# Five weight-preparation steps moved from the last k/v phase to the Wo stage

## What was changed

The five preparation steps leave k/v phase 3 and run in the Wo stage, after its chunks 1, 3, 5, 7 and 9. The queue of SyncE loads batches 4 and 5 and the first pair of batch 6 with nothing between, waits until TensorE has done its last product with the state in q (`o_ready`, T), and then interleaves preparation with the stage loads of batch 6 and the first pair of batch 7. The buffers keep their place. The waits of ScalarE and VectorE for the preparation stores ahead of q are gone; VectorE now waits for them ahead of z, where it clears `adj` in the same memory.

```diff
--- before.py
+++ after.py
@@ -58,7 +58,7 @@
 TOP = 2
 MOE_TILES = TOP * N // P + EXPERTS
 SLOTS = 3
-KV_PREP, AGG_PREP, Z_PREP, PREPS = 0, T // 2, T // 2 + KC, 4 * EXPERTS
+WO_PREP, AGG_PREP, Z_PREP, PREPS = 0, T // 2, T // 2 + KC, 4 * EXPERTS
 F_PREP = Z_PREP + T
 PLACED = -(-E // P)
 KV_PLACED = 7 * T
@@ -309,7 +309,7 @@
         def prep_bufs(name, at):
             return (put(name + "_in", [P, 2, D], F32, at), put(name + "_out", [P, 2, 2, D], F16, at + 2 * 4 * D))
 
-        kv_bufs = prep_bufs("kv_prep", r_adj)
+        wo_bufs = prep_bufs("wo_prep", r_adj)
         agg_bufs = prep_bufs("agg_prep", r_slot + half_bytes)
         z_bufs = prep_bufs("z_prep", r_late + 2 * 4 * D)
         f_bufs = prep_bufs("f_prep", r_slot)
@@ -477,17 +477,20 @@
                     sp.dma_start(expert_w[2 * s + k], bufs[1][:, k].rearrange("p a d -> p (a d)"))\
                         .then_inc(S[f"block_io{2 + k}"], 16)
 
-            pair_load(4, 0)
-            prep_load(kv_bufs, KV_PREP)
+            batch_load(4)
+            batch_load(5)
+            pair_load(6, 0)
+
+            sp.wait_ge(S["o_ready"], T)
+            prep_load(wo_bufs, WO_PREP)
             for i in range(4):
-                prep_store(kv_bufs, i)
-                prep_load(kv_bufs, i + 1)
-                pair_load(4 + (i + 1) // 4, (i + 1) % 4)
-            prep_store(kv_bufs, 4)
+                prep_store(wo_bufs, i)
+                prep_load(wo_bufs, i + 1)
+                pair_load(6 + (i + 1) // 4, (i + 1) % 4)
+            prep_store(wo_bufs, 4)
             for i in range(1, 4):
-                pair_load(5, i)
-            for batch in range(6, 9):
-                batch_load(batch)
+                pair_load(7, i)
+            batch_load(8)
             pair_load(9, 0)
 
             sp.wait_ge(S["s_ready"], KC)
@@ -1354,8 +1357,6 @@
                         prepare()
                     if conv is not None and j == 0:
                         convert(ph + 1, conv, True)
-                    if ph == 3 and j == 1:
-                        prep(kv_bufs, 0 if conv is None else conv + 1)
 
                 (steps_of if ph == 0 else chunk_loop)(act, kv)
 
@@ -1387,14 +1388,14 @@
                     act.activation(ln_hi[:, :, ds(c * P - 3 * P, P)], lnf[:].rearrange("p (k n) -> p k n", n=P),
                                    ACT.Copy).then_inc(S["lnT_hi"], 1)
 
-            for k in range(2):
-                act.wait_ge(S[f"block_io{2 + k}"], prep_full(AGG_PREP))
             q_loop(act, q_body)
 
             def wo_body(c, j, conv):
                 if conv is not None and j == 0:
                     act.wait_ge(S["wo_ready"], c)
                     convert(6, conv, False)
+                if j == 1:
+                    prep(wo_bufs, 0 if conv is None else conv + 1)
 
             chunk_loop(act, wo_body)
             act.wait_ge(S["wo_ready"], T)
@@ -1861,8 +1860,6 @@
                 if at(0, 1):
                     take_state(3)
 
-            for k in range(2):
-                dve.wait_ge(S[f"block_io{2 + k}"], prep_full(AGG_PREP))
             q_loop(dve, q_body)
 
 
@@ -1933,6 +1932,9 @@
                     .then_inc(S["z_lo"], 1)
 
             def z_body(c, j, conv):
+                if c == 0:
+                    for k in range(2):
+                        dve.wait_ge(S[f"block_io{2 + k}"], prep_full(AGG_PREP))
                 if c < Z_FIRST:
                     for t in range(3 * c, min(T, 3 * c + 3)):
                         m = dve.memset(adj[:, t, :], 0.0)
```

## The computation

```python
xn = layernorm(x)
# mixer: k, v twice (K = 2), state = prod over K, then q @ state, layernorm, Wo
q  = xn + xn @ Wq.T + bq
ks = xn + xn @ Wk[i].T + bk[i];  vs = xn + xn @ Wv[i].T + bv[i]
states = einsum('kbhnd,kbhne->kbhde', norm(silu(ks) + .5), vs)
mix = layernorm(einsum('bhnd,bhde->bhne', norm(silu(q) + .5), prod(states))) @ Wo.T + bo
# SAGE: mean over incoming edges, W_self, W_neigh, relu, twice
x = x + gnn(xn, src, dst) + mix
# experts: top 2 of 8, gelu(y @ w1[e].T + b1[e]) @ w2[e].T + b2[e], weighted
x = x + moe(layernorm(x))
```

## Baseline

| | |
|---|---|
| median of 3 runs | 1792.13 us (1791.32 to 1795.83) |
| the profiled execution: time, span | 1795.83 us, 1794.3 us |
| TensorE (PE) busy | 1663.1 us, 93% |
| VectorE (DVE) busy | 983.1 us, 55% |
| ScalarE (ACT) busy | 513.7 us, 29% |
| GpSimd (POOL) busy | 464.4 us, 26% |
| TensorE's idle time before L822, whole span | 8.9 us, of it 3.6 for DVE wslot (L1533) |
| edge placements by GpSimd, L625 | x157, 174.4 us busy |

### One profiled run, no edit

One profiled execution on the slowest core, in us unless ns is written; L12 is line 12 of the kernel. 1 busy time (PEld: TensorE's weight loads), 2 busy tenths in 40 slices (PEclk: granted clock), 3 DMA queues, 4 the chain that ended last, 5 costly groups with the idle time before them and its releaser, 6 DMA issues.

```text
span 1794.3 us, 26167 instructions
## 1 busy us (share of the span) xinstructions
PE 1663.1 (93%) x9056; PEld 849.7 (47%) x9056; DVE 983.1 (55%) x1940; ACT 513.7 (29%) x671; POOL 464.4 (26%) x424
## 2 busy tenths in 40 slices
PE   7999999999999999999999999999996699999960
PEld 3454444444455544445555554444443355545520
DVE  6666877856667633468784655443435323333328
ACT  4442332323335521033331224311111122222210
POOL 2212111148844447700000000022222122222112
PEclk9999999999999999999999999999997799999985
DMA  6210110134301024301123676746656767687444
GB/s 241 75 48 24 48 47 24 47 129 142 118 28 44 24 87 149 118 30 47 58 86 119 216 256 249 258 160 221 211 210 238 274 203 208 177 290 244 83 106 176
DMA packets 72351, 247.33 MB, mean 138 GB/s; under 512 B 11968, under 2 KB 12224, under 8 KB 72256
## 3 DMA queue, kind: packets, MB, share of 16 engines
q1 hardware_dynamic: 47920, 173.77, 27.1%
q0 software_dynamic: 24336, 72.29, 14.0%
HBM read 166.03 MB, written 79.99 MB: 137 GB/s over the span
## 4 chain that ended last, share of the span: by engine, by line
PE 73%; DVE 7%; POOL 7%; DMA 6%; issue 4%; ACT 2%; DVEq 0%; SPq 0%; ACTq 0%; POOLq 0%
PE ps L822 12%; PE ps L823 12%; PE ps L824 12%; POOL bucket_rows L625 5%; PE ps L1070 5%; PE ps L1217 3%; PE ps L832 2%; PE ps L1218 2%; PE ps L1219 2%; PE ps L1159 2%; PE ps L1158 2%; PE ps L1049 2%; PE ps L1054 2%; PE ps L1233 2%; PE ps L1231 2%
## 5 line engine op out<-in xcount | busy, mean ns | idle before, releaser
L822 PE MATMUL ps<-wslot,act_hi 128*128 128x512 f16 x1280 | 488.8, 382 | 8.9 <-DVE wslot L1533 3.6
L823 PE MATMUL ps<-wslot,act_hi 128*128 128x512 f16 x1280 | 488.7, 382 | 0.0
L824 PE MATMUL ps<-wslot,act_lo 128*128 128x512 f16 x1280 | 488.2, 381 | 0.0
L824 PEld LDWEIGHTS ps<-wslot,act_lo 128*128 128x128 f16 (+1 forms) x1280 | 126.0, 98 | 153.4 <-issue 4.1
L822 PEld LDWEIGHTS ps<-wslot,act_hi 128*128 128x128 f16 (+1 forms) x1280 | 126.0, 98 | 151.1 <-issue 7.0
L823 PEld LDWEIGHTS ps<-wslot,act_hi 128*128 128x128 f16 (+1 forms) x1280 | 125.9, 98 | 140.5 <-issue 3.3
L625 POOL DMA_INDIRECT bucket_rows<-pay,idx x157 | 174.4, 1111 | 51.8 <-issue 45.1
L618 POOL TENSOR_TENSOR nrm<-ssq,half_pow 128x8 f32<-128x8 f32 x40 | 77.2, 1930 | 237.6 <-DVE ssq L1781 237.3
L789 POOL DMA_INDIRECT sums<-yo,sum_i x27 | 42.9, 1590 | 257.2 <-DVE yo L2157 240.9
L1533 DVE SCALAR_TENSOR_TENSOR wslot<-stage,wslot 128x1024 f16<-128x1024 f32 (+1 forms) x72 | 84.9, 1221 | 12.0 <-ACT wslot L1275 11.8
L1275 ACT ACTIVATE wslot<-stage 128x1024 f32 (+1 forms) x72 | 72.0, 1045 | 58.4 <-DMA stage<-in_weights 58.4
(11 more groups left out here) (324 smaller groups left out, 2809.8 us busy)
## 6 DMA issues: line engine op xcount, KB each, us to landing
stage<-in_weights SPq DMA_DIRECT2D x72, 512.0 KB, 4.3
expert_slots<-expert_w SPq DMA_DIRECT2D x8, 4096.0 KB, 18.1
z_prep_in<-in_weights SPq DMA_DIRECT2D x20, 512.0 KB, 5.0
expert_w<-z_prep_out SPq DMA_DIRECT2D x20, 512.0 KB, 2.9
f_prep_in<-in_weights SPq DMA_DIRECT2D x18, 512.0 KB, 9.4
expert_w<-f_prep_out SPq DMA_DIRECT2D x18, 512.0 KB, 5.3
agg_prep_in<-in_weights SPq DMA_DIRECT2D x16, 512.0 KB, 6.6
expert_w<-agg_prep_out SPq DMA_DIRECT2D x16, 512.0 KB, 5.9
```

Of the source, the lines that this page charges most:

```text
L822: pe.matmul(ps[:, b, :], lh, w_at(s, pos, 0, 0, 512), start=(pos == 0), stop=False)
L823: pe.matmul(ps[:, b, :], lh, w_at(s, pos, 1, 0, 512), start=False, stop=False)
L824: m = pe.matmul(ps[:, b, :], ll, w_at(s, pos, 0, 0, 512), start=False, stop=(pos == KC - 1))
```

## Expected

TensorE was taken to bound the time where the change acts, idling only at two borders. Minus 7.1 us at the start of q plus 8.5 us at the Wo stage gave plus 1.4 us: 1793.5 us, range 1785 to 1800.

## Timing with the edit

The edit cost 0.51% of the run time.

The changed kernel takes 1799.51 us (median of 5 runs, 1798.55 to 1802.15) against 1792.06 us for the kernel before in the same session (1786.24 to 1795.83): 7.5 us more by the medians, a ratio of 1.0051 with an interval of 1.0037 to 1.0065. It is slower. The execution profiled has a span of 1800.6 us.

The account below looks back on a forecast made before the run.

Parts of the forecast that it names:

- no measurable change: Whole kernel: the time stays within 0.3% of the kernel before, chance 0.53.
- the sum: Whole kernel: minus 7.1 plus 8.5, or plus 1.4 us, giving 1793.5 us.
- the loss: Wo stage and its border with z: placements, landings and low clock add 8.5 us.
- the gain: Start of the q stage: two TensorE waits and lost clock go, together minus 7.1 us.
- the strongest other way: Wo stage: stores and loads hold up GpSimd 2.5 us per chunk, kernel about 1799 us; slower had chance 0.23.
- both waits of TensorE at the start of q: Start of q: waits for the last weight conversion and for an eviction vanish, minus 1.6 and 2.8 us.
- the clock loss behind the second wait: Start of q: work lost to a granted clock of 0.50, then 0.83, is regained, minus 2.7 us.
- the transfers would cost 1 us on each of three chunks and 1 us on the last input row: Wo stage: added stores and loads delay landings GpSimd waits for, plus 4 us.
- four pairs of VectorE passes: Wo stage, before the last conversion: each preparation pair stretches a GpSimd placement from 0.96 to 1.96 us, 4 us in all.
- the longer stall at z: Border of Wo and z: a longer TensorE stall costs 0.5 us more of low clock.

## Review

### Why the prediction missed

**The outcome.** The forecast was 1793.5 us in a range of 1785 to 1800, with no measurable change as the likeliest case. The kernel took 1799.5 us, slower by 7.5 us. The direction of the sum was right, plus 1.4 us, but the loss was put too low and the gain somewhat too high. The mechanism of the case named as the strongest other way, GpSimd held up for longer by the transfers, is what happened. That its figure of about 1799 us met the result is in part luck: it had GpSimd held up by 2.5 us per chunk, and the measured mean is 1.3 us (7.9 us over six chunks).

**Main cause.** Each preparation step sends 1 MB of stores and 1 MB of loads into the DMA engines while GpSimd's own queue has a 512 KB store, a 512 KB load and six placements under way. The Wo stage was paced by that queue: VectorE's eviction of a chunk waits for the store of two chunks back, and the last weight conversion before z waits for a store and an input row. With the transfers alone put into the old kernel's Wo stage, without any pass, it took 12.0 us more (1802.2 against 1790.2 us). With the changed kernel's placements per chunk cut from six to four, TensorE no longer waited beside the same transfers and passes (busy 100.0 of 100.0 us from 640 to 740, against 87.6) and the kernel took 1783.9 us. The store chain of GpSimd is thus the path by which the loss reaches TensorE.

**Step by step.**

- That both waits of TensorE at the start of q would go: right. The wait for the last conversion (1.6 us) and the one for an eviction behind the last preparation store (2.8 us) are not in the new trace.
- That the clock loss behind the second wait, 2.7 us, would be won back: half right. It was counted as certain from one trace. In four traces that all hold the wait of 2.8 us (the old kernel as it was, with the transfers alone, with the passes alone, and with both), the granted clock fell for 8 us in one, for about 4 us in one and not at all in two. The stretch from the first product of phase 3 to GpSimd's first load in Wo took 256.2, 254.8, 253.4 and 253.1 us in them, and 248.1 us in the changed kernel. The gain is thus 5.0 to 5.3 us, and up to 8.1 us where the clock had fallen. The forecast was 7.1 us. By the totals it is 5.9 us: with the loss alone the kernel was 13.4 us slower than before, with loss and gain 7.5.
- That the transfers would cost 1 us on each of three chunks and 1 us on the last input row, 4 us: this is the step that failed. The term was sized at 4 us; with the transfers alone in the old kernel the stage lengthened by 7.2 us and the kernel by 12.0 us. In the changed kernel the chunks beside a preparation step hold landing waits of 3.1 to 3.5 us where they had none, in all 10.4 us of landing waits against 4.8, and the last input row lands in 8.38 instead of 5.24 us: 5.6 + 3.1 = 8.7 us. The price was taken from a chunk beside 1 MB of stage loads (1.46 us); beside 2 MB of stores and loads the wait was more than twice that. The Trainium skill, "DMA: Bandwidth & Descriptors", section "Issuing engines are not separate DMA queues", says that transfers started by SyncE and by GpSimd run on the same 16 DMA engines and interleave; this case agrees, as a 512 KB store from GpSimd's queue landed in 6.2 us (median) instead of 4.8 while SyncE's queue was fuller.
- That four pairs of VectorE passes would cost 4 x 1.0 us: right in mechanism, and its size depends on what runs beside them. The stretch of a placement from 0.96 to 1.97 us is real. The passes alone, in the old kernel, lengthened the stage by 0.8 us, since GpSimd's landing waits fell from 4.8 to 2.5 us; the whole kernel was 0.18% slower with them (0.06 to 0.29%). Put on top of the transfers they lengthened it by 3.7 us (90.1 against 86.4 us, one trace each), since the landing waits then stayed above 10 us; by the medians it was 1.4 us. The Trainium skill, "SBUF — State Buffer", section "SBUF: two separate sides", describes a port pair shared by VectorE and GpSimd which one holds for a whole instruction while the other waits, for a VectorE instruction with two inputs in SBUF only against a GpSimd instruction that reads SBUF. These passes have two inputs in SBUF, and the stretched placements agree with that rule.
- That the longer stall at z would cost 0.5 us of clock: about 1.0 us in these two traces. From GpSimd's first load the first product of z comes 11.2 us later than before, the end of its first chunk 12.2. Here too the clock is partly chance: in the kernel with the passes alone it stayed full after a wait of 2.8 us at this border, and in the kernel before it fell after 2.0 us.

In the two profiles the parts are: phase 3 starts 1.6 us earlier, 8.1 us of gain, 12.2 us of loss, and 3.8 us lost after the first chunk of z, together 6.3 us between the spans. As an estimate for many executions, where the clock part of the gain comes only in some, 12.2 - 5.0 = 7.2 us, near the measured 7.5. Of the 3.8 us, 1.5 arise between the first chunk of z and the first of the second layer: 336.0 us against 334.5. The old kernel with both parts added took 334.7 us there, the changed kernel with four placements per chunk 335.0. The granted clock from 1000 to 1020 us was 0.91 in the changed kernel and 1.00 in those three; it was 0.91 as well in the old kernel with the transfers alone, which took 336.2 us. So this part goes with the clock in some executions, and the moved work alone does not bring it. The rest arises mostly up to the first output of the experts, a stretch that took 353.7 to 357.8 us in the six traces, 353.8 of them in the changed kernel with four placements; its cause was not looked for.

### What to carry to other kernels

When work moves into a stage, ask which queue paces that stage, even where TensorE shows as 98% busy. Here 2.0 us of idle at the border was a sign that GpSimd's store and load chain ran as slowly as TensorE or slower, so every added delay on it went through. Price added transfers by their size against the pacer's own and by when they are issued, and price an engine stretch after subtracting the waits that it hides in, as they will be with the rest of the change: beside the transfers these waits no longer gave way, and the passes cost 3.7 us of the stage instead of 0.8. If a stage has such a pacer, thin its queue first: two placements fewer per chunk turned a loss of 7.5 us into a gain of 6.3. How much the thinning gives without the move was not run.

### What the runs showed of the hardware

- The granted clock after a TensorE wait of 2.8 us at the start of q is not the same in each execution: it fell to the lower of its two levels (0.50, 1.2 GHz) in two of four traces and stayed full in two. Ahead of z it fell after a wait of 2.0 us in the kernel before (0.71 from 732 to 736 us) and stayed full after one of 2.8 us in the old kernel with the passes alone. After waits of 4.6 us and more, seen in three traces, it fell in all three.
- A burst of 2 MB on SyncE's queue goes with a slower landing of a 512 KB load on GpSimd's queue: 8.38 us in the changed kernel and 8.31 us in the old one with both parts added, against 5.24 us in the old kernel and 5.12 us with the passes alone.
- 320 GB/s of DMA traffic over 40 us, against 145, slowed no product of TensorE: 187 products and 40.0 of 40.0 us busy in both.
